# Routing of a mixture-of-experts block: token rows stored by partition, an earlier index matmul, and sixteen scalar compares for the one-hot rows

### What does this kernel compute?

```python
def _L0_ffn_ref(hidden_states, gate_w, w1, w2, shared_gate_up_w, shared_down_w, shared_gate_w):
    x = hidden_states.reshape(-1, h)
    g, u = jnp.split(x @ shared_gate_up_w.T, 2, axis=-1)
    shared = jax.nn.sigmoid(x @ shared_gate_w.T) * (jax.nn.silu(g) * u @ shared_down_w.T)
    probs = jax.nn.softmax((x @ gate_w.T).astype(jnp.float32), axis=-1)
    top_w, top_i = jax.lax.top_k(probs, 2)
    top_w = top_w / jnp.sum(top_w, axis=-1, keepdims=True)
    combine = jnp.zeros((T, 8)).at[jnp.arange(T)[:, None], top_i].set(top_w)
    ge, ue = jnp.split(jnp.einsum('th,eih->tei', x, w1), 2, axis=-1)
    ye = jnp.einsum('tei,ehi->teh', jax.nn.silu(ge) * ue, w2)
    return jnp.einsum('teh,te->th', ye, combine) + shared

x = x + 0.5 * ffn(layernorm(x))
x = x + attention(layernorm(x))
x = x + 0.5 * ffn(layernorm(x))
```

### What was edited?

Four things are changed in both feed-forwards, and one at the end. The normalised tokens and the results lie in DRAM by partition, so that a partition's rows are one contiguous piece, and the token number and the place come out of the matmul in a new code. `slot_tokens` stands between the two halves of `shared_up(7)` instead of behind it. The row within a tile is a subtraction in float32 instead of a bit operation on integers, and both products for the token codes are one instruction. The one-hot rows come from sixteen compares of a bfloat16 table of column numbers with one scalar per partition, instead of one compare of two broadcast operands; the table is copied in each feed-forward. At the end of the last feed-forward three of the `shared_out` steps stand earlier among the adds, and every other output block is stored from ScalarE's DMA queue.

```diff
-VOID = -(-NM // NT) * NT
+ROWS = TOP_K * NT
 AHEAD = (3, 3)
...
 C_P = C_POW + PACK * WORDS
-C_J = C_P + 1
-C_VOID = C_J + TOP_K * NT
+C_VOID = C_P + 2 * TOP_K * NT
 C_ZERO = C_VOID + NM
...
     c[:, C_MP:C_MP + NM] = P * np.arange(NM)
-    c[:, C_P] = r
-    c[:, C_J:C_J + TOP_K * NT] = VOID + np.arange(TOP_K * NT)
-    c[:, C_VOID:C_VOID + NM] = P * np.arange(NM) + r[:, None]
+    c[:, C_P:C_VOID:2] = r[:, None] - 1
+    choice, block = np.divmod(np.arange(TOP_K * NT), NT)
+    c[:, C_P + 1:C_VOID:2] = ROWS + TOP_K * block + choice
+    c[:, C_VOID:C_VOID + NM] = TOP_K * TOK + P * np.arange(NM) + r[:, None]
     c[:, C_COL:C_COL + P] = r
...
         xd = nc.dram_tensor("x_normed", (TOK, D), FP32, kind="Internal").ap()
-        yd = nc.dram_tensor("y_by_token", (VOID * P + TOP_K * TOK, D), FP32, kind="Internal").ap()
+        yd = nc.dram_tensor("y_by_token", (TOP_K * TOK + NM * P, D), FP32, kind="Internal").ap()
...
                 slot = dl
-                slot_f, slot_i, slot_row, slot_tile = [
-                    in_bank(at_tiles + 2 * NE + a * TOP_K * NT, [TOP_K * NT], FP32 if a == 0 else I32) for a in range(4)]
+                slot_i, slot_tile = [in_bank(at_tiles + 2 * NE + a * TOP_K * NT, [TOP_K * NT], I32) for a in range(2)]
+                slot_f = sb("slot_f", [P, TOP_K * NT])
+                slot_row = sb("slot_row", [P, TOP_K * NT])
+                columns = sb("columns", [P, P], BF16)
                 in_words = wg_tile[0:1, 0:PACK * WORDS * (NE - 1)]
...
                             sp.wait_ge(n["xn"], j + HT)
-                            sp.dma_start(xd.rearrange("(j p) d -> p j d", p=P)[:, j:j + HT, :],
+                            sp.dma_start(xd.rearrange("(p j) d -> p j d", p=P)[:, j:j + HT, :],
                                          xn[:, j:j + HT, :]).then_inc(s_xd, 16)
...
                     for j in range(NT):
-                        sp.dma_start(y_buf(j), yd[VOID * P:, :].rearrange("(t j p) d -> j p t d", t=TOP_K, p=P)[j]
+                        sp.dma_start(y_buf(j), yd[0:TOP_K * TOK, :].rearrange("(p j t) d -> j p t d", t=TOP_K, p=P)[j]
                                      ).then_inc(s_y[Y_BUF[j]], 16)
                     if not first:
-                        for j in range(NT):
+                        for j in range(0, NT, 2):
...
                     def scatter(m):
+                        if m == 0:
+                            pool.wait_ge(s_tok, 2)
                         pool.wait_ge(s_ye, m + 1)
...
                         norm_high(act, after, 0, (4, 5))
+                    else:
+                        for j in range(1, NT, 2):
+                            act.wait_ge(s_add, pair_added(j))
+                            act.wait_ge(s_dnv, j + 1)
+                            act.dma_start(out[:, j, :], x_res[:, j, :]).then_inc(s_out, 16)
...
+                        dve.tensor_copy(columns[:, :], cst[:, C_COL:C_COL + P]).then_inc(s_slot, 1)
                         dve.wait_ge(s_rank, 1)
...
                         dve.tensor_copy(slot_i[:, :], slot_f[:, :]).then_inc(s_slot, 1)
-                        dve.wait_ge(s_slot, 1)
+                        dve.wait_ge(s_slot, 2)
                         dve.tensor_scalar(slot_tile[:, :], slot_i[:, :], -P, None, ALU.bitwise_and).then_inc(s_slot, 1)
-                        dve.tensor_scalar(slot_row[:, :], slot_i[:, :], P - 1, None, ALU.bitwise_and).then_inc(s_slot, 1)
+                        dve.wait_ge(s_slot, 3)
+                        dve.tensor_tensor(slot_row[:, :], slot_f[:, :], slot_tile[:, :], ALU.subtract).then_inc(s_slot, 1)
                         copies = [P, TOP_K * NT, NM]
-                        dve.wait_ge(s_slot, 2)
+                        dve.wait_ge(s_slot, 3)
                         link(dve.tensor_tensor(tile_hot[:, :, :], slot_tile[:, :].unsqueeze(2).to_broadcast(copies),
                                                ALU.is_equal))
-                        dve.tensor_scalar(token_hot[:, :, 0, :], tile_hot[:, :, :], cst[:, C_P:C_P + 1], None,
-                                          ALU.mult).then_inc(s_hot, 1)
-                        dve.tensor_tensor(token_hot[:, :, 1, :], tile_hot[:, :, :],
-                                          cst[:, C_J:C_J + TOP_K * NT].unsqueeze(2).to_broadcast(copies),
-                                          ALU.mult).then_inc(s_hot, 1)
+                        both = [P, TOP_K * NT, 2, NM]
+                        dve.tensor_tensor(token_hot[:, :, :, :], tile_hot[:, :, :].unsqueeze(2).to_broadcast(both),
+                                          cst[:, C_P:C_VOID].rearrange("p (q a) -> p q a", a=2)
+                                          .unsqueeze(3).to_broadcast(both), ALU.mult).then_inc(s_hot, 1)
-                        dve.wait_ge(s_slot, 3)
-                        copies = [P, TOP_K * NT, P]
-                        dve.tensor_tensor(row_hot, slot_row[:, :].unsqueeze(2).to_broadcast(copies),
-                                          cst[:, C_COL:C_COL + P].unsqueeze(1).to_broadcast(copies),
-                                          ALU.is_equal).then_inc(s_hot, 1)
+                        dve.wait_ge(s_slot, 4)
+                        for q in range(TOP_K * NT):
+                            ins = dve.tensor_scalar(row_hot[:, q, :], columns[:, :], slot_row[:, q:q + 1], None,
+                                                    ALU.is_equal)
+                        ins.then_inc(s_hot, 1)
...
                         code = bank[5][:, NM:2 * NM]
-                        link(dve.scalar_tensor_tensor(tok_f, code, 0.0, cst[:, C_VOID:C_VOID + NM],
+                        link(dve.tensor_copy(tok_f, code))
+                        link(dve.scalar_tensor_tensor(place[:, :], bank[5][:, 0:NM], float(ROWS), tok_f,
+                                                      ALU.mult, ALU.add))
+                        dve.tensor_scalar(tok_i[:, :], place[:, :], 1, TOK - 1, ALU.logical_shift_right,
+                                          ALU.bitwise_and).then_inc(s_tok, 1)
+                        link(dve.scalar_tensor_tensor(tok_f, tok_f, 0.0, cst[:, C_VOID:C_VOID + NM],
                                                       ALU.is_equal, ALU.mult))
-                        link(dve.tensor_tensor(tok_f, bank[5][:, 0:NM], tok_f, ALU.add))
-                        link(dve.scalar_tensor_tensor(place[:, :], code, float(P), tok_f, ALU.mult, ALU.add))
-                        dve.tensor_scalar(tok_i[:, :], place[:, :], TOK - 1, None,
-                                          ALU.bitwise_and).then_inc(s_tok, 1)
-
+                        dve.wait_ge(s_tok, 1)
+                        dve.tensor_tensor(place[:, :], place[:, :], tok_f, ALU.add).then_inc(s_tok, 1)
                     def gate_weights():
...
                         add(h)
+                        if h == 1 and not after:
+                            for j in (NT // 2, NT // 2 + 1):
+                                shared_out(j)
                         if after and h % 2:
...
                         norm_apply(dve, after, 0, 0)
-                    for j in (NT // 2, NT // 2 + 1):
-                        shared_out(j)
                     if after:
+                        for j in (NT // 2, NT // 2 + 1):
+                            shared_out(j)
                         norm_apply(dve, after, 0, 1)
+                    else:
+                        shared_out(NT - 2)
                     dve.wait_ge(s_dnv, NT // 2 + 2)
                     add(NT // 2 + 1)
+                    if not after:
+                        dve.wait_ge(s_dnv, NT - 1)
                     add(NT - 2)
                         dve.wait_ge(s_add, TOP_K * NT)
-                        for j in (NT - 2, NT - 1):
+                        for j in (NT - 2, NT - 1) if after else (NT - 1,):
                             shared_out(j)
...
-                        pe.wait_ge(s_hot, 3)
+                        pe.wait_ge(s_hot, 2)
                         for q in range(TOP_K * NT):
...
                     first_down(0)
-                    shared_up(7)
-                    slot_tokens()
+                    shared_up(7, slot_tokens)
                     first_down(1)
```

### Where does the old version spend its time?

How to read it: one execution, slowest core, us unless ns; L and a number is a source line. 1 busy time by engine, 2 the same in 40 slices (tenths; PEclk the granted TensorE clock), 3 DMA queues, 4 the chain that set the end, 5 groups by cost and what they waited for, 6 DMA issues and landing times.

```text
span 518.2 us, 10702 instructions
## 1 busy us (share of the span) xinstructions
PE 502.5 (97%) x3329; PEld 451.8 (87%) x3329; DVE 349.1 (67%) x924; ACT 276.4 (53%) x815; POOL 278.8 (54%) x371
## 2 busy tenths in 40 slices
PE   8899999999899999999999999999999899999995
PEld 4687999987798998999998989989998788899985
DVE  5688766589465675765846847758548669776647
ACT  3984566614462663645626636636454475366540
POOL 1896777741862570661743726716542144577750
PEclk9999999999999999999999999999999999999998
DMA  7961332252001001010010010010001240233337
GB/s 268 381 207 45 110 103 102 102 174 71 20 3 61 1 23 61 20 47 13 20 61 0 20 61 0 20 61 20 0 2 40 82 123 0 72 103 102 102 104 234
DMA packets 20128, 39.42 MB, mean 76 GB/s; under 512 B 2944, under 2 KB 10496, under 8 KB 20096
## 3 DMA queue, kind: packets, MB, share of 16 engines
q1 hardware_dynamic: 15680, 26.93, 15.6%
q0 software_dynamic: 4416, 12.06, 7.2%
HBM read 29.81 MB, written 9.18 MB: 75 GB/s over the span
## 4 chain that ended last, share of the span: by engine, by line
PE 84%; DVE 7%; DMA 3%; issue 1%; POOL 1%; ACT 1%; SPq 1%; POOLq 0%; DVEq 0%
PE bank L189 21%; PE bank L191 20%; PE bank L190 20%; PE bank L1725 5%; PE bank L1737 4%; PE bank L1724 3%; PE bank L1766 3%; PE bank L1154 2%; DVE x_res L985 2%; DMA wgu_r<-in_wgu 2%; PE bank L195 1%; PE bank L1764 1%; PE bank L196 1%; DVE xn L243 1%; PE bank L1207 1%
## 5 line engine op out<-in xcount | busy, mean ns | idle before, releaser
L1469 POOL TENSOR_TENSOR s_a<-s_a,rr_a 128x128 f32<-128x128 f32 x64 | 25.7, 402 | 133.7 <-DVE rr_a L1586 132.9
L1519 ACT ACTIVATE s_a<-s_a,mn_a 128x128 f32<-128x128 f32 (+1 forms) x128 | 57.1, 458 | 18.6 <-DVE mn_a L1580 18.4
L189 PE MATMUL bank<-xT_h,area_h 128*128 128x512 f32 x124 | 51.3, 414 | 0.0
L1512 ACT ACTIVATE qk_a<-bank,bias_a 128x512 f32<-128x512 f32 x32 | 22.0, 688 | 51.3 <-PE bank L191 48.6
L191 PE MATMUL bank<-xT_h,area_l 128*128 128x512 f32 x124 | 48.6, 392 | 0.0
L190 PE MATMUL bank<-xT_l,area_h 128*128 128x512 f32 x124 | 48.6, 392 | 0.0
L578 POOL DMA_INDIRECT xn<-x_normed,tok_i_f x38 | 37.0, 974 | 20.2 <-issue 9.8
L1534 ACT ACTIVATE area_h<-bank,bias_a 128x256 fp32r<-128x256 f32 x64 | 29.0, 478 | 29.3 <-PE bank L1766 28.6
L1568 DVE TENSOR_SCALAR qk_a<-bank,bias_a 128x512 f32<-128x512 f32 x32 | 24.0, 750 | 29.9 <-PE bank L191 29.9
L1580 DVE TENSOR_REDUCE mn_a<-s_a 128x1 f32<-128x128 f32 (+1 forms) x128 | 39.2, 348 | 2.2
L1576 DVE SCALAR_TENSOR_TENSOR s_a<-bank,cst 128x384 f32<-128x384 f32 x64 | 35.2, 550 | 8.1 <-PE bank L1725 8.0
(11 more groups left out here) (211 smaller groups left out, 1713.0 us busy)
## 6 DMA issues: line engine op xcount, KB each, us to landing
area<-in_wqkv SPq DMA_DIRECT2D x8, 768.0 KB, 4.2
area_r<-in_w SPq DMA_DIRECT2D x16, 256.0 KB, 4.7
w_r<-in_w SPq DMA_DIRECT2D x8, 352.0 KB, 7.5
x_normed<-xn SPq DMA_DIRECT2D x4, 512.0 KB, 4.9
area<-in_wo SPq DMA_DIRECT2D x8, 256.0 KB, 2.6
xn<-y_by_token SPq DMA_DIRECT2D x8, 256.0 KB, 3.5
x_res<-in_x_in SPq DMA_DIRECT2D x4, 256.0 KB, 4.5
wgu_r<-in_wgu SPq DMA_DIRECT2D x4, 256.0 KB, 7.8
```

Source lines behind the costliest of these rows:

```text
L189: pe.matmul(psum, lhs[0], rhs[0], start=first, stop=False)
L1519: act.activation(s[b][:, cols], s[b][:, cols], ACT.Exp, bias=mn[:, b, t:t + 1], scale=-1.0, accum_out=rs[:, b, t:t + 1]).then_inc(s_e, 1)
```

### How long did it take before?

| what | value |
|---|---|
| device time, median of 3 | 519.8 us (519.43 to 520.16) |
| profiled execution, its own time | 520.1 us |
| profiled execution, span | 518.2 us |
| TensorE busy (PE) | 502.5 us, 97% of the span |
| VectorE busy (DVE) | 349.1 us, 67% |
| GpSimd busy (POOL) | 278.8 us, 54% |
| ScalarE busy (ACT) | 276.4 us, 53% |
| chain that ended last | TensorE 84%, VectorE 7%, DMA 3% |

### Faster or slower?

Slower: a run takes 0.95% more time than it did.

The changed kernel takes 525.01 us (median of 4, 524.6 to 525.69) against 519.98 us: a ratio of 1.0095, 95% interval 1.0083 to 1.0107. It is slower by 5.0 us.

The account below looks back on a forecast made before the run. TensorE (97% busy) was taken as the limit, with VectorE's adds and last stores at the end. Gains of about 0.5, 0.47, 0.2 and 0.1 us, minus 1.3, plus 0.2 of waits, gave about minus 1.1: 518.7 us, range 517.3 to 521.4.

Parts of the forecast that it names:

- one price of the compare for both feed-forwards: Routing, VectorE: sixteen scalar compares take 1.6 to 1.8 us instead of 2.29, if the bfloat16 form streams fast.
- the worst case: Routing: compares at the broadcast's pace, 3.2 us; TensorE waits 1.4 us per feed-forward, about 521.5 us; slower given 0.24.
- The table's copy: VectorE's routing: a copy and a dependent subtraction add about 0.3 us; merging two code products saves 0.2 us.
- What the early index matmul buys: Both feed-forwards: token numbers about 1.5 us sooner, TensorE waiting 0 to 0.3 us; whole change about minus 1.1 us.
- the quicker compare: Routing: VectorE must finish some 0.3 us sooner for the earlier index matmul; compares of 1.6 to 1.8 us decide.
- the wait of 0.48 us ahead of the first expert matmul: First feed-forward, TensorE: VectorE reaches the first tiles sooner and this wait goes, about 0.5 us.
- The end: Last adds and stores: adds' waits of 0.47 and about 0.2 us go; last store perhaps 0.1 us sooner.
- The waits of the last adds for the results' read: End of second feed-forward: earlier scatters and 2 KB reads remove waits of 0.47 us and about 0.2 us more.
- the last store: End of the kernel: it no longer queues behind its neighbour, perhaps 0.1 us sooner.

### Why was the prediction wrong?

The main cause: the sixteen scalar compares are held up by GpSimd's subtractions. In the first feed-forward they took 5.50 us where one broadcast compare took 2.29, TensorE waited 4.45 us at the index matmul, which needs them, and its clock fell to half meanwhile, which cost another 1.95 us in the profiled execution; the kernel went from 519.98 to 525.01 us. With the broadcast compare alone put back the kernel took 518.63 us, faster than the 520 us before the change; with GpSimd's four subtractions moved away the compares took 2.70 us. (The kernel as a whole then took 524.79 us, since VectorE did the subtractions later and TensorE waited 2.89 us for that.)

The trace before had the warning: in the first feed-forward GpSimd's four subtractions, to 41.76 us, lie over the whole compare.

```profile
36.71 5.05 POOL L441 TENSOR_TENSOR area_l<-area_r,area_h 128x512 fp32r<-128x512 f32 x4
...
37.21 2.29 DVE L824 TENSOR_TENSOR rows_f<-bank,cst 128x2048 bf16<-128x2048 int32 x1
```

- **The step that failed: one price of the compare for both feed-forwards, taken from VectorE's rows alone.** The prediction gave sixteen compares 1.6 to 1.8 us, because small scalar operations start 0.10 us apart (a row of 16 columns; a compare has 128), and at worst 3.2 us. With GpSimd idle they took 2.70 us, nearer the worst case, and once they ran free they began about 0.165 us apart; in the second feed-forward, where the end of one subtraction held the first compare, they took 2.90. In the first feed-forward a compare that met a GpSimd subtraction lasted until the subtraction ended: 1.32 beside 1.29 us. The broadcast compare was not held up: 2.29 us in both stages, with the same subtractions beside it in the first. The Trainium skill, "SBUF — State Buffer", section "Who interferes with whom", says that VectorE in a two-port mode and GpSimd exclude each other for a whole instruction, that `copy`, `cast` and `tensor_scalar` can take such a mode when their operands meet its conditions, and that an operation with at most one SBUF input outside those modes does not contend. By that rule the compares and the table's copy can be held up and a broadcast compare with its row numbers in PSUM is not; the trace agrees in all three (1.32 us, 1.16 us against 0.21, 2.29 us in both). No run here had both operands of the broadcast compare in SBUF, so that PSUM is what spares it is not shown.
- **The table's copy** was put at about 0.3 us together with the dependent subtraction. It took 0.21 us in the second feed-forward, with GpSimd idle, and 1.16 in the first, beside another of GpSimd's subtractions.
- **The worst case was too small.** It was compares at the broadcast's pace plus a start each, 1.4 us of waiting in each feed-forward and 521.5 us in all. In the second feed-forward the wait was 0.89 us; in the first it was 4.45, and the loss of TensorE's clock was not thought of.
- **What the early index matmul buys** came out near the size given, in part by luck. The prediction had 1.1 us of gain in all; the change without its compares gained 1.4 to 1.9 us against the two measurements of the kernel before. TensorE then waited 0.16 us at the index matmul, within the 0 to 0.3 us given, though the broadcast compare took 2.29 us: the quicker compare on which the prediction made this hang was not needed. But the wait of 0.48 us ahead of the first expert matmul, which was to vanish, was 0.52 us there: VectorE had its tokens sooner and then waited 0.83 us for ScalarE. Of the 1.4 us by which the profiled span shrank (518.2 to 516.8), 1.0 lies behind the start of the second routing (91.85 us from its first row on TensorE to the end, against 92.84).
- **The end.** The waits of the last adds for the results' read were to go, 0.65 us in all, and the last store was to come 0.1 us sooner. The read began 0.6 us further ahead of the adds, but one wait stayed, 0.54 us, since the third read came 5.76 us after its issue, not 4.45. From the first of these adds to the end of the span the changed kernel took 11.14 us against 11.51: 0.4 us of the 0.77 forecast.

### What carries over to other kernels?

Before an operation of VectorE is changed for a quicker form, look at what GpSimd does in that stretch: a form that is 0.24 us alone was 1.32 us beside a subtraction of GpSimd, while the slower broadcast form with one operand in PSUM kept its 2.29 us beside the same subtractions. Price a change in each stage where it runs, not once. And a wait of TensorE can cost more than its length: 4.45 us of idleness brought 1.95 us at the lower clock.

### What did the runs show of the hardware?

The contention is not a sharing of speed but a wait for whole instructions: between 37.45 and 40.83 us only three compares were done, one for each GpSimd subtraction that they met, and thirteen in the 2.1 us after; the four subtractions took 5.02 us against 5.05 before, so GpSimd lost nothing. TensorE's clock fell to its 1.2 GHz level within waits of 4.45 and 2.89 us, and stayed at 2.4 GHz through one of 3.10 us and shorter ones (1.62 and 0.89 us); what tells these apart stays open. Reading the results in 2 KB pieces, with fewer packets (16,544 in all against 20,128), did not bring the third read sooner: 5.76 against 4.45 us. What held it was not tried.
